# First expert network of a two-layer kernel: results scattered to two planes, tiles in rings of three

**Profile.** The page is one execution under the profiler, slowest core; times in us unless marked ns, Lnnn a source line. Parts: engine busy times, 40 slices in busy tenths (PEclk is TensorE's granted clock), DMA queues, the critical chain, the costliest instruction groups (busy, mean ns, idle before and its releaser), DMA issues. The chain is left out here.

```text
span 2498.2 us, 40581 instructions
## 1 busy us (share of the span) xinstructions
PE 1884.3 (75%) x12452; PEld 1086.7 (43%) x12453; DVE 1748.9 (70%) x2390; ACT 1260.0 (50%) x2426; POOL 1075.7 (43%) x1388
## 2 busy tenths in 40 slices
PE   3788888874209999213799898999988888666995
PEld 2466666674105555112333333333333333444774
DVE  3377777785709999456988888988888886442443
ACT  2688888872102222010466666666666666411442
POOL 2388888891453333553333233323322221236442
PEclk8789898985659999656899999999999999768998
DMA  6232233225011111115455445545554441201124
GB/s 195 70 98 94 93 91 92 94 89 179 29 43 34 35 35 36 44 39 185 144 169 167 147 147 161 158 137 159 159 159 134 136 132 54 70 24 54 55 58 130
DMA packets 262890, 257.86 MB, mean 103 GB/s; under 512 B 22809, under 2 KB 213082, under 8 KB 262458
## 3 DMA queue, kind: packets, MB, share of 16 engines
q1 hardware_dynamic: 243962, 233.68, 30.6%
q0 software_dynamic: 8384, 17.25, 2.2%
q10 hardware_dynamic: 10368, 4.72, 0.7%
HBM read 151.69 MB, written 103.90 MB: 102 GB/s over the span
## 5 line engine op out<-in xcount | busy, mean ns | idle before, releaser
L2149 ACT ACTIVATE at_prob<-at_T 128x512 f32<-128x512 f32 x1024 | 555.5, 595 | 315.6 <-PE at_T L2063 224.5
L2211 DVE TENSOR_REDUCE at_part<-at_S 128x2 f32<-128x1024 f32 x512 | 616.3, 1221 | 11.0
L374 POOL TENSOR_TENSOR all_XN<-mb_h,mb_Crep 128x1024 f32<-128x1024 f32 x128 | 301.3, 2366 | 73.9 <-DVE mb_h L571 67.7
L2135 PE MATMUL at_AC<-at_prob,a_Vg 128*32 128x512 f32 x2048 | 272.7, 604 | 0.3 <-ACT at_prob L2149 0.2
L2063 PE MATMUL at_T<-all_ident,a_slab 128*128 128x128 f32 x1408 | 224.7, 286 | 0.0
L2209 DVE TENSOR_TENSOR at_S<-at_S,a_slab 128x400 f32<-128x400 f32 (+4 forms) x320 | 153.0, 478 | 82.7 <-PE at_S L2037 63.8
L2063 PEld LDWEIGHTS at_T<-all_ident,a_slab 128*128 128x128 f32 x1408 | 148.8, 141 | 79.9 <-issue 79.9
L1176 POOL TENSOR_TENSOR e_hid<-e_t,e_sl 128x512 f32<-128x512 f32 x72 | 91.1, 1265 | 191.3 <-ACT e_sl L1149 191.3
L467 ACT ACTIVATE mb_ub<-mb_uT,mb_BT 128x256 f32<-128x256 f32 x352 | 149.2, 496 | 38.6 <-DVE mb_uT L535 38.6
L1951 POOL TENSOR_TENSOR a_slab<-a_slab,at_qe 128x32 f32<-128x32 f32 x128 | 31.4, 246 | 314.3 <-DMA a_slab<-skew 309.8
L696 PE MATMUL mb_Y<-all_ident,all_XN 128*128 128x128 f32 x1024 | 146.4, 296 | 26.4 <-POOL all_XN L374 26.1
(11 more groups left out here) (284 smaller groups left out, 3937.7 us busy)
## 6 DMA issues: line engine op xcount, KB each, us to landing
skew<-at_qe SPq DMA_DIRECT2D x128, 400.0 KB, 3.1
a_slab<-skew SPq DMA_DIRECT2D x128, 400.0 KB, 3.6
mb_Crep<-mamba_bc SPq DMA_DIRECT2D x128, 256.0 KB, 3.1
mb_Brep<-mamba_bc SPq DMA_DIRECT2D x40, 256.0 KB, 3.6
a_Q<-qk_parts SPq DMA_DIRECT2D x64, 96.0 KB
a_KL<-qk_parts SPq DMA_DIRECT2D x64, 96.0 KB
a_KR<-qk_parts SPq DMA_DIRECT2D x64, 96.0 KB
qk_parts<-at_parts SPq DMA_DIRECT2D x24, 256.0 KB
```

Of the source, the lines that this page charges most:

```text
L374: pool.tensor_tensor(hc[:, t % NK, :, :], h[:, t % NH, :, :], Crep[:, t % NC:t % NC + 1, :].broadcast_to([P, C, W]), ALU.mult).then_inc(s[ ...
L2135: last = pe.matmul(AC[STRIP * h:STRIP * (h + 1), :], Vg[:, x // 2 % 2, kt, h, :], prob[:, (32 * x + 4 * p + h) % NPROB, :], start=(p == 0) ...
L2149: nc.scalar.activation(prob[:, g % NPROB, :], T[:, m % 3, :], ACT.Exp).then_inc(s["t_done"], 1)
L2211: dve.tensor_reduce(part[:, q % 2, half, h:h + 2], S[:, n % 2, :, :], AX, ALU.max, negate=True).then_inc(s["s_done"], 1)
```

**Old kernel.**

- median of three runs: 2503.79 us
- the profiled execution: 2499.89 us
- its span in the profile: 2498.2 us, 40581 instructions
- PE, DVE, ACT, POOL busy over the span: 1884.3, 1748.9, 1260.0, 1075.7 us
- granted TensorE clock, mean: 0.883 of full speed
- scatter of the rows, first to last issue: 651.0 to 732.5 us
- first expert network, first operation to last: 740.4 to 1021.9 us
- layer norm behind it: 1025.1 to 1121.9 us
- ACT in 760 to 1010: Silu, copy of the transposed x: 628 ns, 278 ns a tile
- POOL indirect issue, start to start: 1.26 us (scatter), 1.25 us (gather)

**Task.**

```python
def _expert(x, g, b, W1, b1, W2, b2, Wo, bo):
    x = _layernorm(x, g, b)
    x1 = x @ W1 + b1
    x2 = jnp.clip(x @ W2 + b2, -20.0, 20.0)
    hidden = jnp.clip(x1 * (x2 * jax.nn.sigmoid(x2)), -10000.0, 10000.0)
    return jnp.clip(hidden @ Wo + bo, -10000.0, 10000.0)
xf = _layernorm(x.reshape(-1, Dd), ln_g, ln_b)
logits = xf @ router_w
scores, idx = jax.lax.top_k(logits, K)
gate = jax.nn.softmax(scores, axis=-1)
...
# x = x + sum over the two chosen experts e of gate[e] * _expert(xf, ...)
```

**Patch.** The rows that are scattered to the slots become 130 wide: the row, its gate, and its number in two planes of results (first choices, second choices). The rows exist twice in SBUF, once for each choice; ScalarE makes the second copy. In the expert network all loops are unrolled; inputs are loaded eight tiles ahead by SyncE; the buffers between engines are rings of three (results: four), those in PSUM of two or one. The multiplication writes over its input. The clip of the result reads PSUM, ScalarE multiplies with the gate, and GpSimd scatters the weighted rows to the planes, three tiles later. VectorE's order for a tile t becomes: result of t - 3, bias additions and clip of t, clip of hidden of t - 1. The layer norm behind it loads the planes with eight plain transfers and adds them by quarters, two additions of 1024 elements each.

```diff
@@ layernorm @@
+        if update is not None:
+            update.open(room, CT)
...
+                    if update is not None:
+                        update.fetch(sp)
                     loads(sp)
...
+                if after is not None:
+                    after.begin(dve)
...
-                        update.add(dve, range(c * CT, (c + 1) * CT))
+                        update.add(dve, c)
...
-                    update.gather(pool)
...
+                if after is not None:
+                    after.duplicate(nc, act, s["normed"], CT)
...
-class Combine:
...
+class Cargo:
+    SPARE, EXTRA = 8 * P, 2
+    def __init__(self, nc, room, name, T, D):
+        self.T, self.D = T, D
+        self.rows = room.sb("cargo", [P, 2, T, D + self.EXTRA])
+        self.planes = nc.dram_tensor(f"{name}_planes", (2 * T * P + self.SPARE, D), F32, kind="Internal").ap()
+        self.numbered, self.copied, self.gated = room.sem("numbered"), room.sem("cargo_copied"), room.sem("gated")
+    def number(self, pool):
+        pool.iota(self.rows[:, :, :, self.D + 1].bitcast(I32), pattern=[[self.T * P, 2], [P, self.T]], base=0,
+                  channel_multiplier=1).then_inc(self.numbered, 1)
+        pool.wait_ge(self.numbered, 1)
...
+    def put_gates(self, dve, gate):
+        dve.tensor_copy(self.rows[:, :, :, self.D], gate[:, :, :]).then_inc(self.gated, 1)
...
 class FoldAndDispatch:
+    def begin(self, dve):
+        self.cargo.put_gates(dve, self.gate)
+    def duplicate(self, nc, act, normed, tiles):
+        rows = self.cargo.rows
+        for c in range(self.cargo.T // tiles):
+            at = slice(c * tiles, (c + 1) * tiles)
+            act.wait_ge(normed, c + 1)
+            nc.scalar.activation(rows[:, 1, at, 0:self.cargo.D], rows[:, 0, at, 0:self.cargo.D], ACT.Copy
+                                 ).then_inc(self.cargo.copied, 1)
     def scatter(self, pool, normed, tiles):
+        cargo = self.cargo
+        cargo.number(pool)
         self.buffer.wait(pool)
+        pool.wait_ge(cargo.gated, 1)
+        for c in range(cargo.T // tiles):
+            pool.wait_ge(normed, c + 1)
             for k in range(2):
+                if k:
+                    pool.wait_ge(cargo.copied, c + 1)
+                for t in range(c * tiles, (c + 1) * tiles):
+                    pool.indirect_dma_start(self.buffer.dram, bass.IndirectOffsetOnAxis(ap=self.slot[:, k, t:t + 1], axis=0),
+                                            cargo.rows[:, k, t, :], None).then_inc(self.sent, 16)
+        pool.wait_ge(self.sent, 16 * 2 * cargo.T)
...
+class PlaneSum:
+    def __init__(self, X, cargo_planes):
+        self.X, self.planes = X, cargo_planes
+    def open(self, room, tiles):
+        self.tiles, self.chunks = tiles, self.X.shape[1] // tiles
+        self.got = room.sb("got", [P, self.chunks, 2, tiles, self.X.shape[2]])
+        self.got_in = [room.sem(f"got_in{c}") for c in range(self.chunks)]
+        self.first, self.second = room.sem("first"), room.sem("second")
+    def fetch(self, queue):
+        T, n = self.X.shape[1], self.tiles
+        for c in range(self.chunks):
+            for k in range(2):
+                at = (k * T + c * n) * P
+                queue.dma_start(self.got[:, c, k, :, :], self.planes[at:at + n * P, :].rearrange("(t p) d -> p t d", p=P)
+                                ).then_inc(self.got_in[c], 16)
+    def add(self, dve, c):
+        dve.wait_ge(self.got_in[c], 32)
+        xs = self.X[:, c * self.tiles:(c + 1) * self.tiles, :]
+        dve.tensor_tensor(xs, xs, self.got[:, c, 0, :, :], ALU.add).then_inc(self.first, 1)
+        dve.wait_ge(self.first, c + 1)
+        dve.tensor_tensor(xs, xs, self.got[:, c, 1, :, :], ALU.add).then_inc(self.second, 1)
+        dve.wait_ge(self.second, c + 1)
+def experts_ln(nc, buffer, cargo, tile_expert, ident, experts):
     E, D, H, HC = experts.E, experts.D, experts.H, experts.HC
     w1, w2, wo = experts.w1, experts.w2, experts.wo
     bias1, bias2, biaso = experts.bias1, experts.bias2, experts.biaso
+    NT, NX, NR, NO = tile_expert.shape[1], 8, 3, 4
     CLIP2, CLIP = 20.0, 10000.0
     with Room(nc, "e0") as room:
         sb, sem = room.sb, room.sem
+        xs, xT = sb("xs", [P, NX, D + cargo.EXTRA]), sb("xT", [P, NR, P])
+        t1, t2, sl = sb("t1", [P, NR, H]), sb("t2", [P, NR, H]), sb("sl", [P, NR, H])
+        hT = sb("hT", [P, NR, HC * P])
+        oc, o = sb("oc", [P, NR, D]), sb("o", [P, NO, D])
+        A, B, HP = (room.ps(n, [P, 2, 512]) for n in ("A", "B", "HP"))
+        XP, O = room.ps("XP", [P, P]), room.ps("O", [P, D])
+        names = ("x_turned", "xT_ok", "A_ok", "B_ok", "t2_ok", "clip_ok", "silu_ok", "t1_ok", "h_ok", "h_turned",
+                 "hT_ok", "O_ok", "o_add", "o_clip", "o_ok")
         s = {n: sem(n) for n in names}
+        x_in, o_out = [sem(f"x_in{r}") for r in range(NX)], [sem(f"o_out{r}") for r in range(NO)]
+        def landed(eng, t):
+            eng.wait_ge(o_out[t % NO], 16 * (t // NO + 1))
         with nc.Block() as block:
             @block.sync
             def _(sp):
+                for t in range(NT):
+                    if t >= NX:
+                        landed(sp, t - NX)
+                    sp.dma_start(xs[:, t % NX, :], buffer.dram[t * P:(t + 1) * P, :]).then_inc(x_in[t % NX], 16)
+                for t in range(NT - NO, NT):
+                    landed(sp, t)
+            @block.gpsimd
+            def _(pool):
+                def hidden(t):
+                    pool.wait_ge(s["silu_ok"], t + 1)
+                    pool.wait_ge(s["t1_ok"], t + 1)
+                    pool.tensor_tensor(t1[:, t % NR, :], t1[:, t % NR, :], sl[:, t % NR, :], ALU.mult
+                                       ).then_inc(s["h_ok"], 1)
+                def send(t):
+                    pool.wait_ge(s["o_ok"], t + 1)
+                    pool.indirect_dma_start(cargo.planes, bass.IndirectOffsetOnAxis(
+                        ap=xs[:, t % NX, D + 1:D + 2].bitcast(U32), axis=0), o[:, t % NO, :], None
+                        ).then_inc(o_out[t % NO], 16)
+                for t in range(NT):
+                    hidden(t)
+                    if t >= 3:
+                        send(t - 3)
+                for t in range(NT - 3, NT):
+                    send(t)
+                for t in range(NT - NO, NT):
+                    landed(pool, t)
             @block.tensor
             def _(pe):
+                def turn_x(t):
+                    pe.wait_ge(x_in[t % NX], 16 * (t // NX + 1))
+                    if t:
+                        pe.wait_ge(s["xT_ok"], t)
+                    pe.transpose(XP[:, :], xs[:, t % NX, 0:D], ident[:, :]).then_inc(s["x_turned"], 1)
+                def up(t, e):
+                    pe.wait_ge(s["xT_ok"], t + 1)
+                    if t >= 2:
+                        pe.wait_ge(s["t2_ok"], t - 1)
+                    pe.matmul(B[:, t % 2, 0:H], xT[:, t % NR, :], w2[:, ds(e, 1), :], start=True, stop=True
+                              ).then_inc(s["B_ok"], 1)
+                    if t >= 2:
+                        pe.wait_ge(s["t1_ok"], t - 1)
+                    pe.matmul(A[:, t % 2, 0:H], xT[:, t % NR, :], w1[:, ds(e, 1), :], start=True, stop=True
+                              ).then_inc(s["A_ok"], 1)
+                def turn_h(t):
+                    pe.wait_ge(s["h_ok"], t + 1)
+                    if t >= 2:
+                        pe.wait_ge(s["hT_ok"], t - 1)
                     for c in range(HC):
+                        last = pe.transpose(HP[:, t % 2, c * P:(c + 1) * P], t1[:, t % NR, c * P:(c + 1) * P],
+                                            ident[:, :])
                     last.then_inc(s["h_turned"], 1)
+                def down(t, e):
+                    pe.wait_ge(s["hT_ok"], t + 1)
+                    if t:
+                        pe.wait_ge(s["o_clip"], t)
                     for c in range(HC):
+                        last = pe.matmul(O[:, :], hT[:, t % NR, c * P:(c + 1) * P], wo[:, ds(e, 1), c * D:(c + 1) * D],
+                                         start=(c == 0), stop=(c == HC - 1))
                     last.then_inc(s["O_ok"], 1)
+                chosen = []
+                turn_x(0)
+                turn_x(1)
+                for t in range(NT):
+                    chosen.append(pe.value_load(tile_expert[0:1, t:t + 1], min_val=0, max_val=E - 1))
+                    up(t, chosen[t])
+                    if t + 2 < NT:
+                        turn_x(t + 2)
+                    if t:
+                        turn_h(t - 1)
+                    if t >= 2:
+                        down(t - 2, chosen[t - 2])
+                turn_h(NT - 1)
+                down(NT - 2, chosen[NT - 2])
+                down(NT - 1, chosen[NT - 1])
             @block.scalar
             def _(act):
+                def copy_turned(t):
+                    act.wait_ge(s["x_turned"], t + 1)
+                    if t >= NR:
```

(194 more changed lines are left out.)

78 lines of the change are left out of this document (2 added, 76 removed).

**Estimate beforehand.** It took VectorE to bound the experts before, with TensorE close at 3.15 us a tile after; 2503.8 - 35 (experts) - 54 (third layer norm) + 1 (scatter) = 2416, given as 2417 us, range 2402 to 2438.

**Effect.** The edit saved 4.1% of the run time.

The kernel after takes 2397.89 us, the median of four runs (2394.61 to 2402.74); the kernel before takes 2503.3 us beside it (2499.03 to 2503.91). The ratio is 0.9586, with a 95% interval of 0.9568 to 0.9603: 99 to 108 us less. The forecast was 2417 us, 2402 to 2438.

A forecast was written before the change was run, and what follows sets the result against it.

The forecast's parts named there:

- the row of indirect issues: Layer norm behind the experts: 64 gathers of 1.25 us feed it and make it 97 us; eight plain loads replace them.
- the clip that waits for GpSimd: Experts: VectorE's clip of the result takes 1.05 us, waiting for GpSimd's 1.27 us multiplication; 0.23 us with GpSimd idle.
- the stretch ahead of the second layer norm: Start of the kernel: the prediction gave it no term; the change was said to act only in two later stretches.
- the layer norm ahead of the attention: Third layer norm, behind the experts: from 97 us to some 43 us, so 54 us off.
- the first load's landing: Third layer norm: 7.4 us, as the like load landed, ahead of VectorE's 31 us and a tail of 4.
- The experts: First expert network: 3.73 us a tile becomes 3.2, 72 x 0.53 or 38 us off, less 3 us for the tail.
- the second network's pace: Experts: TensorE's need of 3.15 us a tile, scaled from the second network's 2.29 us a tile.
- this tail: End of the experts: weighting, issue and landing make the tail 3 us longer.
- The slower case: Experts: GpSimd's 1.26 us scatter issue in each tile's chain, 91 us more against 54 saved, about 2541 us; slower: chance 0.03.
- the scatter's allowance: First scatter: its 64 issues stay on the path, ScalarE's copies are ready in time: 0 to 2 us more, summed as 1.
- a rounding up of the sum: Whole kernel: the terms summed to 2416 us, the prediction was given as 2417 us.
- the one clip left from SBUF to SBUF: Experts, VectorE: it comes some 2 us after the start of GpSimd's multiplication.

**Why the prediction was right about the direction and too small in size.**

The kernel after takes 105 us less (99 to 108), the forecast was 87 less, and the time, 2397.9 us, lies 4 us under the range of 2402 to 2438. Both mechanisms of the forecast, the row of indirect issues and the clip that waits for GpSimd, hold. What failed is the size of its sum: it put the stretch ahead of the second layer norm at nothing, without a reason, where the dense fills take 6.0 us off, and it sized the layer norm ahead of the attention at 43 us, where it takes 39.5.

**The main cause is the layer norm ahead of the attention: 58 of the 102 us between the two profiles.** Before, GpSimd issued 64 indirect gathers of 1.25 us one behind the other, and the stretch took 97.5 us; with eight plain loads it takes 39.5. With the gathers alone put back into the changed kernel it takes 98.3 us again, and the kernel 64 us more. The forecast had this mechanism, at 54 us, from 97 to 43 us. It took 7.4 us for the first load's landing, from the second network, where it was 5.4; 31 us for VectorE, where it was 30.6; 4 us for the tail, where it was 3.5; and it rounded the 42.4 up to 43. Mis-sized by 4 us.

**The experts bring 34.7 us; the forecast was 35.** Before, VectorE bounded them, and its clip of the result, from SBUF to SBUF, waited for GpSimd's multiplication: 1.05 us instead of 0.23, ending 0.07 to 0.09 us behind the multiplication in all 53 tiles between 760 and 960 us. Moving that one clip to read PSUM, with loops, rings and order of the kernel before, made it 0.29 us and took 32.0 us off the stretch; moving it back to SBUF in the changed kernel made it 0.68 us and cost 19.5 us. So nearly all of this gain can be had by moving one small operand. The Trainium skill, page "SBUF — State Buffer", section "Who interferes with whom", says that VectorE's two-port modes and GpSimd take one port pair by an exclusive lock, and the page "VectorE: DVE Perf Modes", section "Why PSUM operands drop a tier", that an operand in PSUM rules such a mode out. The traces agree: the clip from SBUF ends 0.07 to 0.10 us behind the multiplication, whether it began 0.3, 0.4 or 0.7 us into it, and the one from PSUM takes 0.29 us in the midst of it.

In the changed kernel TensorE runs without gaps: 3.16 us a tile, as the forecast had it from the second network's pace (3.15, rounded to 3.2), against 3.3 with the clip alone changed. That is about 72 x 0.14 or 10 us for the rings, the unrolled loops and the order together; what each is worth was not tested. 7 of these are given back at the end: from the last clip to the first operation of the next block it is 10.4 us (970.78 to 981.15) where it was 3.1 (1021.94 to 1025.05). The forecast had 3 us for this tail, 4 too few, and 3.2 us a tile, some 3 us too many in 72 tiles. These two errors cancelled: that the term came out at 35 is in part luck. The slower case that the forecast named, GpSimd's scatter issue standing in each tile's chain for 91 us more, did not come.

**What failed was a missing term at the start.** The forecast let everything before the second layer norm stand as it was. But the buffer of the first network became 130 wide, and the nine fills that clear it became dense: before, they took 512 bytes at a time from rows that are 130 wide in SBUF. Their issue with the others' shortened from 25.5 to 20.8 us, and the second block began 4.8 us sooner. With the dense fills alone the kernel before took 6.0 us less (3 to 9). In the two profiles this stretch is 9.5 us shorter; but five traces with the same dense fills lie 5.0 to 11.6 us ahead there, and one with the old fills 2.9, so part of the 9.5 is the variation between executions, whose cause stays open.

The forecast was off by 19 us in all. 4 of them are the layer norm, 9.5 the start (6 by the fills), 2 the scatter's allowance and a rounding up of the sum. The remaining 3 are the difference between the two profiled executions, 102 us apart, and the medians, 105 apart.

**The order of VectorE's work was placed rightly and given no price.** The forecast said that VectorE takes the result and the bias additions while GpSimd multiplies, with the clip from PSUM, and that the one clip left from SBUF to SBUF comes some 2 us after the multiplication's start. So it is: it begins 1.97 us behind it in the tile looked at (859.65 and 857.68 us). It took that clip as undisturbed, where it takes 0.54 us in the mean and not 0.43. What it did not see is what else hangs on the order. The result has one buffer in PSUM, so the next product with Wo waits for its clip. With the bias additions put first, that clip stands behind a wait for TensorE's next products, the two engines take turns at 5.04 us a tile, and the kernel takes 2527.6 us, 133 more and slower than before. I had expected no difference, or 25 us at most. That the single buffer is the cause is read from the waits; a second one was not tried.

The scatter's 64 issues stayed on the path as forecast (97.3 and 97.5 us around them), and ScalarE's copies held nobody up: GpSimd's 63 gaps between the issues are 0.30 us each.

**What to carry to other kernels.**

Count the issues of indirect transfers that stand in a row on a path: here 64 of 1.25 us were dearer than all other work of their layer norm. Scattering early, where the engine has room, so that a plain load can follow, was worth 58 us. When a small VectorE operation between two SBUF buffers ends each time just behind GpSimd's operation beside it, try letting it read PSUM before anything is restructured: here that alone was worth 32 us. And where a PSUM buffer is single, put the operation that frees it ahead of any wait for the engine that needs it.

**What I had not expected of the hardware.**

- A fill of 512 KB by pieces of 512 bytes (eight in a partition) moved 270 to 300 GB/s, and one of 520 KB by dense rows 400 to 418, with the same engines 90% busy or more.
- The other clip, 512 wide from SBUF to SBUF, takes 0.43 us with GpSimd idle, but 0.64 to 0.69 when it begins 0.5 to 0.6 us into GpSimd's issue of an indirect transfer (1.01 us). In the kernel after, between 760 and 960 us, 29 of 63 took 0.64 to 0.69, and all of these began 0.5 to 0.6 us into an issue (the one at 859.65 ends 0.22 us behind it). 30 that began 0.3 to 0.4 us into one took 0.43. Whether the clip waits or runs at half rate the rows do not tell. TensorE bounds in this kernel, so it should cost little there; that was not tested.
- A block that ends in GpSimd's indirect transfers is followed by some 8 us in which no engine works: 8.7 us from the end of the last issue (971.49 + 0.96) to the next block, 7.9 us behind the scatter of the kernel before (732.46 to 740.35). Landing took 2.2 us of the first; what the rest is was not tested. Where the block ended in plain stores (the experts of the kernel before) it was 3.1 us from the last clip.
